# Row loads held back behind the stores of the transposed half, XW's store behind them, and four row blocks loaded into the empty second half

## What was changed

Row blocks 4 to 7 are loaded without a wait into the second half of `big`, which nothing fills before row block 8 is turned, and TensorE turns them from there; row blocks 8 to 11 take the ring slots of 0 to 3, and 12 to 15 those of 8 to 11. The loads of row blocks 14 and 15 are issued only when all stores of the first half have landed. XW's store moves from ScalarE's queue, early, to SyncE's, behind these loads and the broadcast of w; the broadcast of s into `row_bc` follows it, and its exponential is taken at step 9 instead of 5. The semaphores of the last reloads are shared by pairs of tiles.

```diff
--- before.py
+++ after.py
@@ -70,7 +70,7 @@
     WSORT = 3
 
     H1_TURN = {0: T - 1}
-    ROW_EXP_AT = 5
+    ROW_EXP_AT = 9
     H1_CARRIES = {2 + k: (2 * k, 2 * k + 1) for k in range(T // 2)}
     H1_CARRIES_AT = 10
 
@@ -237,11 +237,12 @@
          x_loaded, sum_sb, prod_done, res_ok) = [sems[n] for n in names]
         ld_x = [sem("ld_x0"), sem("ld_x1")]
         ld_adj = [sem(f"ld_adj{s}") for s in range(RING)]
+        ld_wide = [sem(f"ld_wide{s}") for s in range(RING)]
         adj_t_stored = [sem("adj_t_stored0"), sem("adj_t_stored1")]
         carry_stored = [sem("carry_stored0"), sem("carry_stored1")]
         gathered = [sem(f"gathered{k}") for k in range(HALF_RING)]
         xw_gathered = [sem(f"xw_gathered{t}") for t in range(T)]
-        reloaded = [[sem(f"reloaded{h}_{t}") for t in range(T)] for h in range(2)]
+        reloaded = [[sem(f"reloaded{h}_{t}") for t in range(T // 2)] for h in range(2)]
         stored = sem("stored")
 
         PIECE_T = 2
@@ -258,9 +259,13 @@
             sp.dma_start(a_in, a_halves).then_inc(ld_a, 16)
             def load_row(r):
                 s = r % RING
-                if r >= RING:
-
-                    sp.wait_ge(adj_turned, (r - RING + 1) * C)
+                if RING <= r < 2 * RING:
+                    sp.dma_start(big[:, 2 * s:2 * s + 2, H:N],
+                                 adj[r * P:(r + 1) * P, :].rearrange("p (t i) -> p t i", t=2)).then_inc(ld_wide[s], 16)
+                    return
+                if r >= 2 * RING:
+
+                    sp.wait_ge(adj_turned, ((r - 2 * RING if r < 3 * RING else r - RING) + 1) * C)
                 sp.dma_start(ring[:, s, 0:N], adj[r * P:(r + 1) * P, :]).then_inc(ld_adj[s], 16)
 
             for r in range(T - 2):
@@ -274,18 +279,21 @@
             sp.wait_ge(adj_sb, T // 2 * C)
             for k in range(PIECES):
                 store_piece(0, k)
+            sp.wait_ge(s_line_ok, 1)
+            sp.dma_start(s_line_dram.rearrange("o (t p) -> (o t) p", p=P), s_line).then_inc(s_stored, 16)
+            sp.wait_ge(adj_t_stored[0], 16 * PIECES)
             for r in range(T - 2, T):
                 load_row(r)
 
-            sp.wait_ge(s_line_ok, 1)
-            sp.dma_start(s_line_dram.rearrange("o (t p) -> (o t) p", p=P), s_line).then_inc(s_stored, 16)
-            sp.wait_ge(s_stored, 16)
-            sp.dma_start(row_bc[:, :], s_line_dram.broadcast_to((P, N))).then_inc(row_loaded, 16)
             sp.wait_ge(w_line_ok, 1)
             sp.dma_start(w_line_dram.rearrange("o (t p) -> (o t) p", p=P), w_line).then_inc(w_stored, 16)
             sp.wait_ge(w_stored, 16)
             sp.wait_ge(node_done, 1)
             sp.dma_start(w_bc[:, N // 2:N], w_line_dram[:, N // 2:N].broadcast_to((P, N // 2))).then_inc(w_loaded, 16)
+            sp.wait_ge(xw_sb, XW_BANKS)
+            sp.dma_start(xw_dram.rearrange("(t p) f -> p t f", p=P), table[:, :, 0:FO]).then_inc(xw_stored, 16)
+            sp.wait_ge(s_stored, 16)
+            sp.dma_start(row_bc[:, :], s_line_dram.broadcast_to((P, N))).then_inc(row_loaded, 16)
 
             sp.wait_ge(adj_sb, T * C)
             for k in range(PIECES):
@@ -295,7 +303,7 @@
                 store_piece(1, k)
 
             def reload(h, t):
-                sp.dma_start(half_of(h, t), adj_t[h][t * P:(t + 1) * P, :]).then_inc(reloaded[h][t], 16)
+                sp.dma_start(half_of(h, t), adj_t[h][t * P:(t + 1) * P, :]).then_inc(reloaded[h][t // 2], 16)
 
             for t in range(T):
                 sp.wait_ge(att_used, (t + 1) * HC)
@@ -390,14 +398,20 @@
             def turn_group(r, g):
 
                 if g == 0:
-                    pe.wait_ge(ld_adj[r % RING], (r // RING + 1) * 16)
+                    if RING <= r < 2 * RING:
+                        pe.wait_ge(ld_wide[r % RING], 16)
+                    else:
+                        pe.wait_ge(ld_adj[r % RING], max(r // RING, 1) * 16)
                 if r:
 
                     pe.wait_ge(adj_sb, (r - 1) * C + g + 1)
                 for k in range(G):
                     t = g * G + k
-                    last = nc.tensor.transpose(ps[:, C + g, k * P:(k + 1) * P],
-                                               ring[:, r % RING, t * P:(t + 1) * P], ident[:])
+                    if RING <= r < 2 * RING:
+                        tile = half_of(1, 2 * (r % RING) + t // (T // 2), t % (T // 2) * P, P)
+                    else:
+                        tile = ring[:, r % RING, t * P:(t + 1) * P]
+                    last = nc.tensor.transpose(ps[:, C + g, k * P:(k + 1) * P], tile, ident[:])
                 last.then_inc(adj_turned, 1)
 
             def turn_adj(r):
@@ -601,7 +615,7 @@
                     pe.wait_ge(sum_sb, HC + 1)
                 if t == T // 2 + G:
                     pe.wait_ge(sum_sb, HC + 2)
-                pe.wait_ge(reloaded[first // (T // 2)][t], 16)
+                pe.wait_ge(reloaded[first // (T // 2)][t // 2], 32)
                 for j in range(n):
                     i = first + j
                     last = nc.tensor.matmul(ps[:, bank, j * P:(j + 1) * P],
@@ -658,7 +672,6 @@
                 nc.scalar.copy(h_t[:, g * CH:(g + 1) * CH], ps[:, g, :]).then_inc(act_h_sb, 1)
             copy_turned(0)
             act.wait_ge(xw_sb, XW_BANKS)
-            act.dma_start(xw_dram.rearrange("(t p) f -> p t f", p=P), table[:, :, 0:FO]).then_inc(xw_stored, 16)
             copy_turned(1)
             act.wait_ge(tri_ok, 9)
             act.wait_ge(wa_done, 1)
```

## The program it belongs to

```python
XW = matmul(X, W)                       # X = relu(layernorm(x))
s_col = matmul(XW, a[0, :f])
s_row = matmul(XW, a[0, f:])
Z1 = leaky_relu(s_row[:, None] + s_col[None, :], negative_slope=0.01)
den = exp(Z1)
num = matmul(A, den)
att = where(num != 0, den / where(num != 0, num, 1.0), 0.0)
H = matmul(A, matmul(att, XW))
out = x + H
```

## Where the time went without the edit

| what | value |
|---|---|
| median of 3 runs | 328.26 us (327.35 to 328.29) |
| the profiled execution | 328.97 us, its span 327.0 us |
| TensorE busy | 308.6 us, 94% of the span |
| VectorE busy | 218.4 us, 67% |
| ScalarE busy | 184.5 us, 56% |
| bytes moved | 75.22 MB, mean 230 GB/s |
| row block loads | 16 of 1024 KB, median 7.8 us from issue to landing |
| stores of the transposed matrix | 16 of 1024 KB, median 16.9 us |
| gathers | 64, median 6.2 us |

### Its profile

The page is one execution under the profiler, slowest core; times in us unless marked ns, Lnnn a source line. Parts: engine busy times, 40 slices in busy tenths (PEclk is TensorE's granted clock), DMA queues, the critical chain, the costliest instruction groups (busy, mean ns, idle before and its releaser), DMA issues.

```text
span 327.0 us, 6147 instructions
## 1 busy us (share of the span) xinstructions
PE 308.6 (94%) x2222; PEld 225.7 (69%) x2222; DVE 218.4 (67%) x322; ACT 184.5 (56%) x284; POOL 100.2 (31%) x107
## 2 busy tenths in 40 slices
PE   8999886991999999899999999999999999999996
PEld 4999785581633433466666666467777789999996
DVE  5769969850144468999999984789999887010101
ACT  1749988224352135999999961169999777000000
POOL 2000102205276567878873333434300000000000
PEclk9999997897699999999999999999999999999999
DMA  8999999996999995046989875200433366430112
GB/s 266 419 289 379 382 392 421 415 403 240 348 356 413 415 384 213 18 148 223 309 298 355 286 238 195 78 9 6 130 131 128 92 195 228 136 127 0 34 34 66
DMA packets 28707, 75.22 MB, mean 230 GB/s; under 512 B 6626, under 2 KB 13188, under 8 KB 26500
## 3 DMA queue, kind: packets, MB, share of 16 engines
q1 hardware_dynamic: 16500, 55.14, 45.3%
q0 software_dynamic: 9728, 18.37, 16.5%
q10 hardware_dynamic: 2448, 1.31, 1.4%
HBM read 71.89 MB, written 19.15 MB: 278 GB/s over the span
## 4 chain that ended last, share of the span: by engine, by line
PE 86%; DMA 6%; DVE 3%; ACT 2%; issue 1%; ACTq 1%; DVEq 0%; POOLq 0%
PE ps L575 33%; PE ps L607 17%; PE ps L587 17%; PE ps L399 5%; PE ps L525 5%; DMA ring<-in_adj 2%; DMA adj_t<-den_now 2%; DMA ring<-adj_t,slot_idx 2%; PE ps L417 1%; DVE big L970 1%; PE ps L464 1%; PE ps L471 1%; PE ps L410 1%; ACT big L647 1%; PE ps L444 1%
## 5 line engine op out<-in xcount | busy, mean ns | idle before, releaser
L575 PE MATMUL ps<-ring,den_now 128*128 128x512 f32 x256 | 121.4, 607 | 8.7 <-DMA ring<-adj_t,slot_idx 6.7
L970 DVE SCALAR_TENSOR_TENSOR big<-big,goes_on,ps 128x1024 f32 x64 | 81.7, 1277 | 46.8 <-PE ps L575 46.6
L372 POOL DMA_INDIRECT ring<-adj_t,slot_idx x64 | 73.2, 1144 | 78.4 <-PE ps L575 48.5
L575 PEld LDWEIGHTS ps<-ring,den_now 128*128 128x128 f32 x256 | 44.9, 192 | 56.6 <-issue 54.1
L587 PEld LDWEIGHTS ps<-table,big 128*128 128x128 f32 x512 | 61.7, 192 | 12.9 <-issue 12.9
L587 PE MATMUL ps<-table,big 128*128 128x128 f32 x512 | 62.2, 275 | 0.0
L607 PEld LDWEIGHTS ps<-row_bc,big 128*128 128x128 f32 x512 | 59.3, 192 | 2.9 <-issue 2.9
L607 PE MATMUL ps<-row_bc,big 128*128 128x128 f32 x512 | 60.6, 275 | 0.0
L727 ACT ACTIVATE den_now<-reg_w,slot_np,slot_gp 128x128 f32 x64 | 30.4, 486 | 32.6 <-PE ps L575 17.3
L741 ACT ACTIVATE reg_sq<-big 128x1024 f32<-128x1024 f32 x32 | 33.5, 1046 | 15.4 <-DVE big L970 9.8
L981 DVE SCALAR_TENSOR_TENSOR reg_n<-row_bc,w_inv,big 128x1024 f32<-128x1024 f32 x32 | 41.0, 1283 | 1.6
(11 more groups left out here) (171 smaller groups left out, 154.6 us busy)
## 6 DMA issues: line engine op xcount, KB each, us to landing
ring<-in_adj SPq DMA_DIRECT2D x16, 1024.0 KB, 7.8
adj_t<-big SPq DMA_DIRECT2D x16, 1024.0 KB, 16.9
big<-adj_t SPq DMA_DIRECT2D x32, 512.0 KB, 3.9
reg_w<-in_x SPq DMA_DIRECT2D x2, 512.0 KB, 4.3
xw_dram<-table ACTq DMA_DIRECT2D x1, 1024.0 KB, 6.5
ring<-adj_t,slot_idx POOLq DMA_INDIRECT x64, 6.2
row_bc<-s_line_dram SPq DMA_DIRECT2D x1, 1024.0 KB, 4.5
out<-ring SPq DMA_DIRECT2D x3, 256.0 KB, 2.3
```

Source lines behind the costliest of these rows:

```text
L372: nc.gpsimd.indirect_dma_start(out=half_slots[k], out_offset=None, in_=adj_t[h], in_offset=bass.IndirectOffsetOnAxis(ap=slot_idx[:, s:s + ...
L575: nc.tensor.matmul(ps[:, b + c, :], den_now[:, k, :], half_slots[k][:, c * CH:(c + 1) * CH], start=True, stop=True).then_inc(num_done, 1)
L970: V.scalar_tensor_tensor(out=part, in0=part, scalar=goes_on[:, s:s + 1], in1=ps[:, b:b + HC, :].rearrange("p b n -> p (b n)"), op0=ALU.mul ...
```

## Expected

Transfers were taken to bound the kernel where the change acts. From 328.3 us, 4.4 for the earlier first gather and 0.4 for row 11's wait came off, 0.4 for XW's store was added: 323.9 us, range 321.5 to 327.6.

## Measured

New time over old: 1.005, so close to no change.

| kernel | median | lowest to highest | ratio to before, 95% interval |
|---|---|---|---|
| before | 328.26 us (20 runs) | 325.42 to 330.22 | |
| changed | 329.72 us (20 runs) | 328.04 to 331.41 | 1.005, 1.0029 to 1.0072 |

The change costs 0.5%. The profiled execution took 329.67 us, with a span of 327.7 us, TensorE busy 307.3 us. A gathered step is the work on one gathered slot, counted from 0; its products are L575 before and L589 after. The first gathered step came 3.75 us sooner, and by step 3 the lead had grown to 6.5 us; all of it was given back between 103 and 134 us. Behind that nothing more changes: step 20 starts 0.77 us later than before, and the span is 0.7 us longer.

What follows compares the result with a forecast made beforehand.

Steps and rivals of the forecast that it cites:

- XW's store moves there, and eight gathers in flight should hide most of it: From 90 us on, queues full: XW's store, 1 MB or 2.6 us of transfers, mostly hidden by gathers; 0.4 us charged.
- The first gather 4.4 us sooner, at 77.3 us: Before the first gathered step: first-half stores and carries land sooner, so the first gather lands near 77.3 us, gaining 4.4 us.
- The clock, for which the sum counted nothing: At TensorE's stop before the first gathered step: the shorter stop probably still lowers the clock, so no gain counted.
- The wait for row block 11, 0.4 us counted: TensorE's 0.75 us wait for row 11 goes; 0.4 us counted, since the comparisons behind are near their own limit.
- The way to the other side: Rows 14 and 15 come no sooner, XW's store and row broadcast delay gathers: near 328.8 us; chance of slower 0.08.

## Afterwards

### Why the prediction was wrong

**The outcome.** The forecast was 323.9 us, a gain of 4.4 us; the changed kernel took 329.72 us against 328.26, 0.5% more. The main cause is XW's store, put behind the broadcast of w in SyncE's order: it was issued at 77.89 us and landed 16.8 us later, and GpSimd, which must have it before its first gather of XW, stood 8.80 us with the adjacency gathers of steps 9 and on behind that wait. TensorE, which had no stop in that stretch before, then had eight, 6.94 us together. (A gathered step, counted from 0, is the work on one gathered slot.) Letting GpSimd issue four more adjacency gathers before that wait, with the store left late, brought the kernel to 323.2 us; moving the store late in the kernel before, with nothing else changed, took that one from 327.79 to 330.62 us. The loss needs a second condition for its full size: the gathers issued from 105 to 112 us took 14.2 us to land (11.2 before). The second half's stores are most of that: holding them back by four steps, with the stop left in, brought the landing to 9.1 us and the kernel to 325.55 us.

**"XW's store moves there, and eight gathers in flight should hide most of it", priced at 0.4 us.** This is the step that failed. Its price was some 5.4 to 6.5 us, which is what came back (by the ratios to the kernel before, and by the medians) when the four gathers went ahead of the wait. The prediction priced the store as 2.6 us of transfers and asked whether the transfer engines could bear them. They can: with a spare megabyte stored in the same place, for which nobody waits, and XW's own store early, the kernel took 322.85 us. What was not priced is who waits for the store. GpSimd's program wants it right after the gather of step 8, and issues in order, so the gathers already on their way were used up with none behind them: step 9's left at 96.27 us, 2 us later than before, and that step began after TensorE's first stop. Both times to compare stood in the trace of before: the first XW gather left at 93.04 us, some 11 us after the first gathered step, and a store issued behind the broadcast of w would leave close to 80 us among full queues, where the row stores' median was 16.9 us. From these, with the kernel 4.4 us ahead, an estimate has GpSimd ask near 88.6 us and be served near 97; measured, it asked at 86.2 and was served at 94.7.

**The first gather 4.4 us sooner, at 77.3 us.** The forecast let the row blocks loaded ahead bring the first half's stores to land sooner, and the small carry stores and the gather behind them. It was nearly right in its sum, not in its parts. The gather left at 70.89 (forecast 71.3), took 7.11 us and not 6.04, and the first step began at 78.13, 3.75 us sooner. The stores of the first half landed by 69.21, not 65.4: from 30 to 40 us the transfer engines were busy for a share of only 0.62 (1.00 before), because row blocks 12 and 13 still had to wait for ring slots, and the stores, behind them in SyncE's order, began at 41.59 us as before. So row block 14 landed near 74.1, not by about 72, and turning it took 3.63 us at the lower clock, until 0.36 us before the first step. Nor does the gain come from the row loads alone, as the sum had it. XW's store moved late in the kernel before, with no other change, brought the first step to 78.91 us, and so did the other parts of the change with XW's store left early; both together gave 78.13 (one trace of each).

**The clock, for which the sum counted nothing.** Too cautious. Instead of one stop of 6.70 us there were two, 3.72 us before row block 14 and 0.36 us before the gathered step, and the granted clock was 0.81 from 75 to 82 us and 1.00 from 82 to 90 us, where it had been 0.67 and 0.65. The first step took 1.95 us instead of 3.75, and turning row block 15 behind it 1.91 instead of 2.95. That is how a lead of 3.75 us became 6.5 us by step 3.

**The wait for row block 11, 0.4 us counted.** It went: in the changed kernel TensorE takes row blocks 8 to 12 without a stop, and the products that make the carry rows begin at 54.81 us instead of 56.35. That is 1.5 us sooner, where the sum had 0.4 and left the carry stores at their old time.

**The way to the other side.** As the strongest way to no gain the prediction named XW's store and the row broadcast delaying the gathers behind them, at 328.8 us, with a chance of 0.08 for slower. That is near the measured 329.72, but not for its reason: it was thought of as traffic, tied to carry stores that land no sooner. They did land sooner, at 69.95 us instead of 74.77, and the loss came all the same, from the wait.

What stays open: the runs do not split TensorE's 6.94 us of stops between late leaving and slow landing, since more gathers ahead of the wait or later stores of the second half each take most of them away. The two are not independent either: behind its stop GpSimd issued the gathers closer together, and no run shows what that alone adds to their landing. In three orders (XW's store early with the spare store late; more gathers ahead of the wait; XW's store early with the second half's stores held) the kernel ends near 323 us, about 5 us of the 6.5 us lead kept. Neither the later broadcast of s and its exponential nor the shared semaphores were changed alone. Whether stores of the first half that begin sooner would give more was not tried.

### What to carry to other kernels

Before a store is moved behind other work, look for its readers in every engine's program order, and compare the time at which the first one asks with the time at which the store can land at the rate of that stretch; all that stands behind that reader waits too. A prefetch of n steps hides latency only while its issuer is not stopped: a lead gained upstream makes the issuer ask sooner and turns a wait with slack into one on the path. And where stores that are not urgent share full transfer engines with gathers that are, look at when the stores are released: here holding eight of them back by four steps took the gathers' landing from 18.9 to 8.4 us and gave 2.75 us, while the kernel that moved the most bytes, 76.27 MB, was among the fastest.

### What the runs showed of the hardware

A broadcast load issued by SyncE right behind XW's store, which has rows of 512 bytes, kept SyncE's queue for 9.35 us; it was 7.12 us behind the spare store of the same shape, and 0.43 us with no such store ahead. In that way the late store also held back the second half's stores, from 83.42 us to 85.58 (spare store) or 87.77 us. This is the likely reason why putting XW's store early alone gave less (326.17 us) than doing so with a spare store left in its place (322.85 us): gathers issued from 98 to 105 us took 18.9 us to land in the first and 14.3 us in the second, and 8.4 us when XW's store was early and the second half's stores were held back by four steps. But the start of these stores does not set the landing alone. In the kernel before with XW's store moved late they also began at 83.42 us, and its gathers of 98 to 105 us took 9.9 us; GpSimd had issued none for 11.42 us there. Why the broadcast kept SyncE's queue so long, no run took apart.

GpSimd needs 0.96 to 0.99 us and a gap of 0.30 us for each gather that it issues, so two adjacency gathers and one of XW take 3.87 us (from 94.99 to 98.86 us in the changed kernel). Two steps of TensorE without carry products take 3.64 us (nine in 16.37 us before). So from step 10 on GpSimd cannot win back any distance while TensorE runs without a stop: what a stop ahead of that stretch takes stays lost in it.
